# Shared experts as a loop behind the tile table, with the scatter behind it too, in a mixture-of-experts kernel

## The edit

- The groups in which experts are chosen become (0 to 5), (6 to 11), (12 to 15) instead of (0 to 1), (2 to 7), (8 to 15).
- The choice of the last group and the tile table are done in one go, ahead of the shared experts.
- GpSimd waits for the finished tile table before its first scatter.
- The shared experts become a hardware loop of four trips with four token tiles each. ScalarE first copies the tile's transposed tokens into a two-deep buffer from which TensorE reads.
- The weighing of the tokens' choices on VectorE comes behind the shared experts instead of between their units.
- A routed tile's weights come in two transfers: 128 partitions x 704 columns, and 88 partitions x 512 columns. Before, it was one of 128 x 1216.

```diff
-        GROUP = ((0, 2), (2, 8), (8, 16))
+        ST = 4
+        UNITS = 2 * ST
+        GROUP = ((0, 6), (6, 12), (12, 16))
...
-                sp.dma_start(w[u][:, :], a["experts"][ds(e, 1), :, :].rearrange("a p n -> (a p) n")).then_inc(w_ld[u], 16)
+                mine = a["experts"][ds(e, 1), :, :].rearrange("a p n -> (a p) n")
+                sp.dma_start(w[u][:, 0:WIN], mine[:, 0:WIN]).then_inc(w_ld[u], 16)
+                sp.dma_start(w[u][0:MH, WIN:WIN + WOUT], mine[0:MH, WIN:WIN + WOUT]).then_inc(w_ld[u], 16)
...
+            gp.wait_ge(tables, 2)
             for g, (first, last) in enumerate(GROUP):
                 gp.wait_ge(slots_ready, g + 1)
...
+            def copy_h(q, tl):
+                act.wait_ge(sg_mm, q * UNITS + 2 * max(tl - 2, -1) + 4)
+                act.copy(rT[tl % 2][:, :], h2T[:, ds((q * ST + tl) * D, D)]).then_inc(rc_ready, 1)
...
+            with act.Fori(0, T // ST) as q:
+                for n in range(2):
+                    copy_h(q, n)
+                for n in range(2):
+                    shared_silu(q, n)
+                for n in range(UNITS):
+                    shared_hidden(q, n)
+                    if n % 2 == 0 and n // 2 + 2 < ST:
+                        copy_h(q, n // 2 + 2)
+                    if n + 2 < UNITS:
+                        shared_silu(q, n + 2)
...
+            choose(END)
+            count_group(END)
+            place(END)
+            tile_table()
+            keep_table()
...
+            with v.Fori(0, T // ST) as q:
...
+            for j in range(-1, TOPK):
+                weigh_tokens(j)
...
+            positions(END)
+            count_chosen()
+            spread_table()
             pe.wait_ge(ld_ws, 32)
             pe.wait_ge(folded, 2)
-            for n in range(2):
-                shared_gate(n)
             pe.wait_ge(x_used, T)
-            for n in range(UNITS):
-                shared_turn(n)
-                if n + 2 < UNITS:
-                    shared_gate(n + 2)
-                shared_down(n)
-                if n == 4:
-                    positions(END)
-                if n == 5:
-                    count_chosen()
-                if n == 9:
-                    spread_table()
+            with pe.Fori(0, T // ST) as q:
+                for n in range(2):
+                    shared_gate(q, n)
+                for n in range(UNITS):
+                    shared_turn(q, n)
+                    if n + 2 < UNITS:
+                        shared_gate(q, n + 2)
+                    shared_down(q, n)
...
-                pe.wait_ge(w_ld[u % U], ring)
+                pe.wait_ge(w_ld[u % U], 2 * ring)
```

More of the change, by code:

```diff
@@ L884, in mixture @@
         U = 8
-        UNITS = 2 * T
+        ST = 4
+        UNITS = 2 * ST
         PADG = 16
         PADE = E + 8
-        GROUP = ((0, 2), (2, 8), (8, 16))
+        GROUP = ((0, 6), (6, 12), (12, 16))
         gate, lower, limits, numbers, tokens, own, regions = routing
@@ L971, in mixture @@
         folded = sem("folded3")
+        rc_ready = sem("rc_ready3")
         sg_mm = sem("sg_mm3")
@@ L994, in mixture @@
         END = len(GROUP) - 1
-        CREDIT = {r_mm: U, r_used: 2, g_mm: 2, hid_ready: 2, h_mm: 2, h_used: 2, y_mm: U, y_ready: 2}
+        CREDIT = {rc_ready: 2, sg_mm: 2, s_hid: 2, sh_mm: 2, sh_used: 2, sd_mm: 2, s_added: 2, r_mm: U, r_used: 2, g_mm: 2, hid_ready: 2, h_mm: 2, h_used: 2, y_mm: U, y_ready: 2}
         t3 = lambda z, n=E: z[:, :].rearrange("p (t n) -> p t n", n=n)
@@ L1097, in _, with shared_silu, shared_hidden @@
             act.preload_act_table(ACT.Silu)
[L1099 to L1102, removed]
+            def copy_h(q, tl):
+                act.wait_ge(sg_mm, q * UNITS + 2 * max(tl - 2, -1) + 4)
+                act.copy(rT[tl % 2][:, :], h2T[:, ds((q * ST + tl) * D, D)]).then_inc(rc_ready, 1)
+            def shared_silu(q, n):
+                act.wait_ge(sg_mm, q * UNITS + n + 3)
+                act.wait_ge(s_hid, q * UNITS + n + 1)
                 act.activation(ex[n % 2][:, :], p_g[n % 2][:, 0:M], ACT.Silu).then_inc(s_silued, 1)
[L1105 to L1108, removed]
+            def shared_hidden(q, n):
+                act.wait_ge(sh_mm, q * UNITS + n + 3)
+                act.wait_ge(sd_mm, q * UNITS + n + 1)
                 act.copy(hidT[n % 2][:, :], p_h[n % 2][0:MH, 0:2 * P]).then_inc(sh_used, 1)
-            for n in range(2):
-                shared_silu(n)
-            for n in range(UNITS):
-                shared_hidden(n)
-                if n + 2 < UNITS:
-                    shared_silu(n + 2)
+            with act.Fori(0, T // ST) as q:
[9 more added lines that the diff above has]
+                        shared_silu(q, n + 2)
             def copy_rows(n, u):
@@ L1308, in _, with shared_hid @@
                         place(g)
[L1309 to L1312, removed]
-                v.tensor_tensor(hid[n % 2][:, :], ex[n % 2][:, :], p_g[n % 2][:, M:2 * M], ALU.mult).then_inc(s_hid, 1)
[L1315 to L1327, removed]
-                if n == 4:
-                    count_group(END)
-                if n == 5:
[L1331 to L1342, removed]
+            choose(END)
[3 more added lines that the diff above has]
+            keep_table()
+            def shared_hid(q, n):
+                v.wait_ge(s_silued, q * UNITS + n + 1)
+                v.wait_ge(sh_mm, q * UNITS + n + 1)
+                v.tensor_tensor(hid[n % 2][:, :], ex[n % 2][:, :], p_g[n % 2][:, M:2 * M], ALU.mult).then_inc(s_hid, 1)
+            with v.Fori(0, T // ST) as q:
+                for n in range(2):
+                    shared_hid(q, n)
+                for n in range(UNITS):
+                    if n + 2 < UNITS:
+                        shared_hid(q, n + 2)
+                    if n % 2 == 1:
+                        xt = x[:, ds((q * ST + n // 2) * D, D)]
+                        v.wait_ge(sd_mm, q * UNITS + n + 3)
+                        v.tensor_tensor(xt, p_y[n // 2 % 2][:, 0:D], xt, ALU.add).then_inc(s_added, 1)
+            for j in range(-1, TOPK):
+                weigh_tokens(j)
             def silu(n, u):
@@ L1468, in _, with shared_gate, shared_turn @@
                         positions(g)
[L1470 to L1473, removed]
+            def shared_gate(q, n):
+                pe.wait_ge(rc_ready, q * ST + n // 2 + 3)
+                pe.wait_ge(s_hid, q * UNITS + n + 1)
                 for k in range(DK):
-                    last = pe.matmul(p_g[n % 2][:, 0:2 * M], h2T[:, t * D + k * P:t * D + (k + 1) * P],
+                    last = pe.matmul(p_g[n % 2][:, 0:2 * M], rT[n // 2 % 2][:, k * P:(k + 1) * P],
                                      ws[n % 2][:, k * 2 * M:(k + 1) * 2 * M], start=(k == 0), stop=(k == DK - 1))
                 last.then_inc(sg_mm, 1)
[L1479 to L1482, removed]
+            def shared_turn(q, n):
+                pe.wait_ge(s_hid, q * UNITS + n + 3)
+                pe.wait_ge(sh_used, q * UNITS + n + 1)
                 for k in range(2):
@@ L1485, in shared_turn, with shared_down @@
                 last.then_inc(sh_mm, 1)
[L1487 to L1491, removed]
+            def shared_down(q, n):
+                pe.wait_ge(sh_used, q * UNITS + n + 3)
+                pe.wait_ge(s_added, q * ST + n // 2 + 1)
                 for k in range(2):
-                    last = pe.matmul(p_y[t % 2][:, 0:D], hidT[n % 2][:, k * P:(k + 1) * P],
+                    last = pe.matmul(p_y[n // 2 % 2][:, 0:D], hidT[n % 2][:, k * P:(k + 1) * P],
                                      ws[n % 2][0:MH, WIN + k * D:WIN + (k + 1) * D], start=(n % 2 == 0 and k == 0),
@@ L1556, in _ @@
             pe.wait_ge(tables, 2)
-            pe.wait_ge(s_added, T)
+            pe.wait_ge(s_added, T + 2)
             turn_rows(0, 0, 16)
```

## The computation

```python
scores = sigmoid(x @ gate_w)                       # [T, 32]
# the best 2 of 4 groups are masked out, then the best 6 of what is left are taken
weights, selected_experts = ...                    # [T, 6]
xs = x_exp[sort_idx]                               # tokens sorted by expert
g = ragged_dot(xs, w_gate, group_sizes)
u = ragged_dot(xs, w_up, group_sizes)
d = ragged_dot(silu(g) * u, w_down, group_sizes)
expert_out = sum(unsorted(d) * weights[..., None], axis=1)
shared = silu(x @ sw_gate) * (x @ sw_up) @ sw_down # every token, hidden width 2 * 176
out = expert_out + shared
```

## Baseline

| What | Value |
|---|---|
| Time, median of 3 runs | 2294.09 us (2291.74 to 2306.93) |
| Profiled execution: time / span | 2293.13 us / 2291.3 us |
| Busy: PE, DVE, ACT, POOL | 93%, 66%, 60%, 58% |
| Granted TensorE clock, mean | 0.955 |
| Weight loads of the routed loop | 128, 608 KB each |
| Row loads of the routed loop | 128, 131.5 KB each |

### Its profile

How to read it: one execution, slowest core, us unless ns; L and a number is a source line. 1 busy time by engine, 2 the same in 40 slices (tenths; PEclk the granted TensorE clock), 3 DMA queues, 4 the chain that set the end, 5 groups by cost and what they waited for, 6 DMA issues and landing times. The chain is left out here.

```text
span 2291.3 us, 38677 instructions
## 1 busy us (share of the span) xinstructions
PE 2121.6 (93%) x10554; PEld 1417.2 (62%) x10554; DVE 1511.6 (66%) x3046; ACT 1373.3 (60%) x1927; POOL 1339.8 (58%) x762
## 2 busy tenths in 40 slices
PE   5887999999999999999999999999997797999990
PEld 3643666666666666666666666666656675777760
DVE  4445777777777777767777777767724553555557
ACT  2420667777677777777677777777674323555540
POOL 1000677777777777777777777777784573333330
PEclk8786999999999999999999999999998898999995
DMA  5117993000000000000000000000001256999977
GB/s 165 40 46 305 403 402 114 0 0 0 0 0 0 0 0 0 0 0 0 0 0 0 0 0 0 0 0 0 1 1 46 78 191 221 349 359 356 359 277 256
DMA packets 90336, 227.35 MB, mean 99 GB/s; under 512 B 13198, under 2 KB 46904, under 8 KB 90040
## 3 DMA queue, kind: packets, MB, share of 16 engines
q1 hardware_dynamic: 77240, 195.03, 23.9%
q0 software_dynamic: 10752, 29.72, 3.4%
q10 hardware_dynamic: 2304, 2.10, 0.3%
HBM read 125.52 MB, written 101.28 MB: 99 GB/s over the span
## 5 line engine op out<-in xcount | busy, mean ns | idle before, releaser
L632 POOL TENSOR_TENSOR prob_lo<-prob,prob_hi 128x1024 f16<-128x1024 f32 x512 | 1108.2, 2176 | 436.4 <-ACT prob_hi L651 426.2
L649 ACT ACTIVATE prob<-p_s,prob_scale 128x1024 f32<-128x1024 f32 x512 | 571.4, 1116 | 463.7 <-PE p_s L798 457.3
L684 DVE TENSOR_REDUCE maxes<-p_m 128x1 f32<-128x512 f32 x1024 | 700.7, 691 | 120.4 <-PE p_m L771 103.5
L651 ACT ACTIVATE prob_hi<-p_s,prob_scale 128x1024 f16<-128x1024 f32 x512 | 567.3, 1108 | 0.0
L771 PE MATMUL p_m<-k_hi,q_hi 96*128 96x512 f32 x1024 | 421.1, 414 | 10.4 <-DVE maxes L684 7.7
L798 PE MATMUL p_s<-q_hi,k_hi 97*128 97x512 f32 x1024 | 359.8, 432 | 5.6 <-ACT prob_hi L651 3.9
L798 PE MATMUL p_s<-q_lo,k_hi 97*128 97x512 f32 x1024 | 323.6, 397 | 0.0
L798 PE MATMUL p_s<-q_hi,k_lo 97*128 97x512 f32 x1024 | 323.0, 397 | 0.0
L771 PEld LDWEIGHTS p_m<-k_hi,q_hi 96*128 96x128 f32 x1024 | 195.3, 191 | 91.7 <-DVE maxes L684 35.1
L798 PEld LDWEIGHTS p_s<-q_hi,k_hi 97*128 97x128 f32 x1024 | 171.3, 189 | 121.3 <-issue 68.0
L1059 POOL DMA_INDIRECT ranked_out<-y,dest x128 | 122.7, 959 | 209.1 <-DVE y L1363 206.4
(11 more groups left out here) (231 smaller groups left out, 2242.7 us busy)
## 6 DMA issues: line engine op xcount, KB each, us to landing
w<-in_experts SPq DMA_DIRECT2D x128, 608.0 KB, 5.1
expert_rows<-zeros SPq DMA_DIRECT2D x129, 526.0 KB, 9.5
rows<-expert_rows SPq DMA_DIRECT2D x128, 131.5 KB, 4.1
got<-ranked_out SPq DMA_DIRECT2D x16, 768.0 KB, 11.1
wqb<-in_wqb SPq DMA_DIRECT2D x16, 341.0 KB, 3.0
x<-in_x SPq DMA_DIRECT2D x1, 2048.0 KB, 8.4
cbar<-in_woT SPq DMA_DIRECT2D x1, 2048.0 KB
ranked_out<-y,dest POOLq DMA_INDIRECT x128, 4.9
```

The lines of the kernel that those rows point to most:

```text
L632: gp.tensor_tensor(prob_lo[s % NB][:, :], prob[s % 2][:, :], prob_hi[s % NB][:, :], ALU.subtract).then_inc(lo_ready, 1)
L649: act.activation(prob[s % 2][:, :], p_s[s % 2][:, :], ACT.Exp, bias=prob_scale[:, :], scale=SCALE)
L651: act.activation(prob_hi[s % NB][:, :], p_s[s % 2][:, :], ACT.Exp, bias=prob_scale[:, :], scale=SCALE).then_inc(p_ready, 1)
L684: v.tensor_reduce(maxes[:, n:n + 1], p_m[n % 2][:, :], AX.X, ALU.max).then_inc(max_used, 1)
```

## A guess before measuring

GpSimd's scatter was taken to bound the time before the routed loop, and TensorE the loop itself. The sum was 2294 + 56 (later loop start) - 1 (smaller transfers) = 2349 us, between 2332 and 2361 us 8 times in 10.

## On the chip

New time over old: 1.0662, so slower.

The changed kernel takes 2446.95 us, median of ten runs (2444.03 to 2453.12), beside 2295.57 us for the kernel before, here also the median of ten. The ratio is 1.0662, with a 95% interval of 1.0644 to 1.0680: 6.6% slower. The forecast was 2349 us.

The account below looks back on a forecast made before the run.

Parts of the forecast that it names:

- The scatter's wait: Before the routed loop: all 96 scatters wait for the tile table, the last ends near 1956 us, the loop starts some 56 us later.
- Shared experts and weighing off the path: Before the routed loop: shared experts (about 80 us) and weighing (some 15 us more) end inside the scatter's 123 us, costing nothing.
- The smaller transfers bring nothing or very little: Routed loop: TensorE is the limit, so 528 KB of weights in place of 608 KB gain about nothing (1 us).
- The strongest way to the other side: Routed loop: DMA paces it, its 310 us shrink by up to 28, table ten us earlier; near 2311 us; within 1%: 0.05.

## Review

### Why the prediction was right about the start and wrong about the loop

The direction was right, the size was not: 55 us slower were forecast and 151 us came. The main cause of the measured outcome is in the routed loop, which lost 97 us because SyncE, which issues the loads, needs longer per tile for three transfers than TensorE needs to work on one: a tile took 3.26 us where it had taken 2.49. The other 54 us are the scatter behind the tile table. With the weights in one transfer again and all else of the change kept, the kernel took 2354.9 us, near the forecast of 2349.

**The scatter's wait: right, in mechanism and size.** The prediction put the table near 1834 us, the end of the last scatter near 1956, and the routed loop 56 us later. They came at 1830.7, 1954.6 and 54.1 us later. It held that 96 scatters in one run of 122.7 us (1.27 us from one to the next) can't hide behind 80 us of shared experts. With the scatters alone started early again, the kernel went from 2446.95 to 2403.25 us.

**Shared experts and weighing off the path: right.** As a loop of four trips they end at 1910.2 us, and VectorE's weighing at 1926 us, both inside the scatter's time. With the scatter early the weighing does come onto the path and costs 8.77 us.

**"The smaller transfers bring nothing or very little": the step that failed.** The sum gave the split weight loads a gain of 1 us and no cost; they cost 92 us. The argument looked at TensorE (full) and at the DMA engines (full), asked which of the two the bytes would relieve, and never priced the engine that issues. SyncE's issues are only 0.33 us long in the records, but each load whose address comes from the tile table has a register load ahead of it. In the loop of the kernel before, a tile's weight load and row load together took SyncE 2.49 us from issue to issue, as long as TensorE took for a tile, with no wait recorded after the loop's start; the time from a row load's issue to its use fell from 8.6 us at tile 8 to 6.1 us at tile 40 and stayed near there. So SyncE had no time to spare; the lead of its first loads covered what it fell behind. (The opening bursts, at 2.28 us per tile, would have let one expect 0.2 us of slack.) The second transfer brought SyncE's time to 3.34 us per tile in the stretch that was read, and the whole loop to 3.26 us per tile.

That it is SyncE's time is shown from both sides. With both transfers kept in their sizes and one of SyncE's two register loads per tile left out (the look-up of the expert with it), the loop fell from 3.26 to 2.70 us per tile and the kernel to 2376.41 us. With one transfer again and one useless register load more on SyncE, the loop went from 2.53 to 3.16 us per tile and the kernel from 2354.9 to 2432.4 us, with not a byte changed. A register load is thus worth 0.6 us of SyncE's time per tile.

**The strongest way to the other side did not happen.** It had DMA pace the loop and fewer bytes shorten it by up to 28 us. With one transfer of 608 KB the loop ran at 2.53 us per tile; with 528 KB in two and SyncE relieved it ran at 2.70, the DMA engines nearly full (0.98) at 300 GB/s beside 355. Fewer bytes in this form kept the DMA engines busy for longer, not shorter. The Trainium skill, "DMA: Bandwidth & Descriptors", section "Why a DMA increments its semaphore by 16 and not by 1", says that a transfer runs on the largest number of engines up to 16 that divides its outer dimension, which for 88 partitions is 11. An estimate by that page of the Trainium skill: eight partitions of 704 and eight of 512 float32 columns, 38.0 KB on each of those 11 engines, as much as eight partitions of 1216 columns before. No row here shows single engines. The same section of the Trainium skill says that the issuing sequencer then writes the missing part of the semaphore's count itself. That this costs time is not shown: the record of the second weight issue is 0.35 us long with 88 partitions and 0.33 us with 128. The larger difference lies behind that record, in the gap up to the row issue.

**What stays open.** With the second transfer padded from 88 to 128 partitions the kernel took 2417.19 instead of 2446.95 us, and the mean time from the second weight issue to the row issue fell from 1.54 to 1.25 us. By an estimate from these two means that is 37 us over 128 tiles, enough for the whole difference; what fills the longer gap is not shown. Nor is it shown why the loop with SyncE relieved stayed at 2.70 us per tile: unevenly loaded DMA engines and smaller packets would both fit, and no run tells them apart.

### What to carry to other kernels

Before a transfer in a loop is split, add up the issuing engine's time per step (issues and the register loads that give their addresses, read from issue to issue over many steps of the loop; the opening bursts gave 2.28 us here where the loop took 2.49) and compare it with the step of the engine that paces the loop; bytes saved are worth nothing where that sum crosses over. An issuing engine that has lost its lead shows as waits for a transfer that was only just issued, while the DMA engines are no longer full. Work that is strictly serial on one engine (here 96 scatters of 1.27 us) belongs as early as its inputs allow, and a single added wait ahead of it moves its whole length.

### What the runs showed of the hardware that was not expected

- A register load on SyncE from a table in on-chip memory costs 0.6 to 0.7 us: the time from a row load's issue to the next weight load's is mostly 1.22 us with it and at its shortest about 0.53 us without it, and one more per tile cost 0.63 us per tile. SyncE's timeline has no record for this time, only the issues.
- A transfer over 88 partitions was dearer here than one over 128: with the second transfer padded to 128 partitions, 80 KB more per tile, the kernel was 30 us faster.
- The busy share of the DMA engines is a poor measure of their work: it read 1.00 at 356 GB/s in the kernel before, 0.98 at 300 GB/s with split transfers and SyncE relieved, and 0.90 at 278 GB/s where SyncE was slowed with the transfers unchanged.
